# A two-layer gated cross-attention and mixture-of-experts kernel: second layer's key product moved behind the second batch's exponentials, activation table loads written as stages, orders of all four engines redrawn

**Profile.** How to read it: one execution, slowest core, us unless ns; L and a number is a source line. 1 busy time by engine, 2 the same in 40 slices (tenths; PEclk the granted TensorE clock), 3 DMA queues, 4 the chain that set the end, 5 groups by cost and what they waited for, 6 DMA issues and landing times.

```text
span 102.7 us, 1935 instructions; the slowest of 8 cores (99.9 to 102.7 us)
## 1 busy us (share of the span) xinstructions
PE 92.0 (90%) x618; PEld 61.5 (60%) x624; DVE 71.6 (70%) x252; ACT 63.4 (62%) x140; POOL 26.8 (26%) x56
## 2 busy tenths in 40 slices
PE   5979999948986999999999999999996999788991
PEld 2244574423542649325847488877795887378990
DVE  5288797949688596699984637868789641887531
ACT  4146339470397659976989797863488429595400
POOL 7349979808672004000000720420000000000000
PEclk9999999999999999999999999999999999999999
DMA  2899999999930000000000000000000000000001
GB/s 65 162 277 239 286 273 308 353 361 261 280 141 2 0 0 6 3 0 0 0 0 0 0 0 10 0 0 0 0 0 0 6 0 0 0 0 0 6 0 51
DMA packets 3433, 7.94 MB, mean 77 GB/s; under 512 B 544, under 2 KB 1472, under 8 KB 3296
## 3 DMA queue, kind: packets, MB, share of 16 engines
q1 hardware_dynamic: 3424, 7.82, 26.4%
HBM read 7.69 MB, written 0.13 MB: 76 GB/s over the span
## 4 chain that ended last, share of the span: by engine, by line
PE 55%; DMA 12%; ACT 9%; SPq 9%; DVE 8%; issue 5%; DVEq 0%; ACTq 0%
DMA W<-in_w 12%; PE bank L1021 10%; PE bank L1004 5%; PE bank L1093 4%; ACT L567 4%; PE bank L885 4%; PE bank L810 3%; PE bank L920 3%; PE bank L1066 2%; SPq L434 2%; SPq L438 2%; PE bank L896 2%; PE bank L909 2%; PE bank L814 2%; PE bank L946 2%
## 5 line engine op out<-in xcount | busy, mean ns | idle before, releaser
L1218 DVE TENSOR_REDUCE mx<-bank 128x16 f32<-128x512 f32 x18 | 12.0, 687 | 4.5 <-PE bank L814 3.4
L567 ACT ACT_TABLE_LOAD x9 | 11.5, 1283 | 0.2
L1021 PE MATMUL bank<-wdn,MID 128*128 128x256 f32 (+1 forms) x48 | 11.5, 382 | 0.1
L1021 PEld LDWEIGHTS bank<-wdn,MID 128*128 128x128 f32 (+1 forms) x48 | 8.8, 190 | 2.2 <-issue 0.8
L496 POOL TENSOR_SCALAR XN<-X,less_mean,rstd 128x128 f32<-128x128 f32 x18 | 8.9, 508 | 1.9 <-ACT rstd L580 1.7
L383 POOL TENSOR_SCALAR PX<-P 128x512 f32<-128x512 f32 x4 | 2.6, 658 | 24.9 <-DVE P L1286 22.9
L613 ACT ACTIVATE PT<-bank 128x512 f32<-128x512 f32 x16 | 8.3, 597 | 0.1
L1038 PE MATMUL bank<-idle 128*128 128x512 bf16 x21 | 7.1, 489 | 1.1 <-POOL idle L499 1.1
L810 PE MATMUL bank<-KR,QR 128*128 128x512 f32 x16 | 7.7, 511 | 0.1
L635 ACT ACTIVATE MID<-bank,bup 128x256 f32<-128x256 f32 (+1 forms) x12 | 5.2, 470 | 3.8 <-PE bank L1004 3.7
L1195 DVE BATCH_NORM_STATS2 stats<-bank 128x6 f32<-128x128 f32 x20 | 4.9, 290 | 3.6 <-PE bank L920 3.4
(11 more groups left out here) (193 smaller groups left out, 207.7 us busy)
## 6 DMA issues: line engine op xcount, KB each, us to landing
XBT<-in_x_t SPq DMA_DIRECT2D x4, 256.0 KB, 10.3
wdn<-in_w_down SPq DMA_DIRECT2D x1, 1024.0 KB, 15.3
W<-in_w SPq DMA_DIRECT2D x1, 848.0 KB, 12.0
X<-in_x SPq DMA_DIRECT2D x3, 256.0 KB, 7.5
wup<-in_w_up SPq DMA_DIRECT2D x1, 682.0 KB, 9.0
wdn<-in_w_dn SPq DMA_DIRECT2D x1, 576.0 KB, 16.8
wup<-in_w_up SPq DMA_DIRECT2D x1, 576.0 KB, 17.7
wdn<-in_w_tail SPq DMA_DIRECT2D x1, 384.0 KB, 16.3
```

What stands on the lines that cost most here:

```text
L567: act.preload_act_table_set(name)
L1021: ins = pe.matmul(bank[k][:, 2 * D * (g % 2):2 * D * (g % 2) + 2 * D], MID[0:rows_in, NF * g + f, 128 * j:128 * j + 128], wdn[0:rows_in, f ...
L1218: dve.tensor_reduce(mx[:, at, :], bank[k][:].rearrange("p (h k) -> p h k", h=H), AX_X, ALU.max)\
```

**Timings so far.**

- time before: 104.94 us, median of 3 runs (104.06 to 106.07)
- the profiled execution's own time: 104.49 us
- its span on the slowest core: 102.7 us (other cores 99.9 to 101.7)
- TensorE matmul busy: 92.0 us, 90%
- VectorE, ScalarE, GpSimd busy: 71.6, 63.4, 26.8 us
- ScalarE table loads within the span, after the first: 9 x 1283 ns, 11.5 us
- idle matmuls (L1038), which compute nothing: 21, 7.1 us
- granted TensorE clock: 1.0 of full speed throughout

**Reference program.**

```python
    def _L0_xattn_ref(query, key, value, key_padding_mask, Wq, bq, Wk, bk, Wv, bv, Wo, bo):
        import jax, jax.numpy as jnp
        import numpy as np
        B, S, E, H = (2, 256, 128, 16)
        DK = E // H
        b = query.shape[0]
        q = (query @ Wq.T + bq).reshape(b, -1, H, DK).transpose(0, 2, 1, 3)
        k = (key @ Wk.T + bk).reshape(b, -1, H, DK).transpose(0, 2, 1, 3)
        v = (value @ Wv.T + bv).reshape(b, -1, H, DK).transpose(0, 2, 1, 3)
        scores = jnp.einsum('bhqd,bhkd->bhqk', q, k) / np.sqrt(DK)
        mask = key_padding_mask[:, None, :, :] == 0
        scores = jnp.where(mask, -jnp.inf, scores)
        attn = jax.nn.softmax(scores, axis=-1)
        attn = jnp.where(mask, 0.0, attn)
        x = jnp.einsum('bhqk,bhkd->bhqd', attn, v)
        x = x.transpose(0, 2, 1, 3).reshape(b, -1, H * DK)
        return x @ Wo.T + bo
    def _L0_ffn_ref(x, Wr, br, W_up, b_up, W_down, b_down):
        import jax, jax.numpy as jnp
        import numpy as np
        B, S, H = (4, 256, 128)
        E = 8
        GS = 2
        NG = E // GS
        F = int(H * 4 * (2.0 / 3.0))
        b, s, h = x.shape
        n_tok = b * s
        k = n_tok // E
        xf = x.reshape(n_tok, h)
        logits = xf @ Wr + br
        Sm = jax.nn.softmax(logits, axis=-1)
        G_t, idx_t = jax.lax.top_k(Sm.T, k)
        G = G_t.T
        idx = idx_t.T
        tokens = xf[idx]
        group = jnp.arange(E) // GS
        Wu = W_up[group]
        bu = b_up[group]
        mid = jax.nn.silu(jnp.einsum('keh,ehf->kef', tokens, Wu) + bu)
        out = jnp.einsum('kef,efh->keh', mid, W_down) + b_down
        y = jnp.zeros_like(xf).at[idx].add(G[..., None] * out)
        return y.reshape(b, s, h)
    def _L1_xattn_ref(x, y, mask, ...):
        ...
    def _L1_ffn_ref(x, shared_up, shared_down, routed_up, routed_down, router_w):
        import jax, jax.numpy as jnp
        import numpy as np
        H_DIM, E_DIM = (128, 64)
        N_SHARED, N_ROUTED, TOP_K = (2, 16, 4)
        B, S = (4, 256)
        b, s, h = x.shape
        xt = x.reshape(-1, h)
        up_s = jnp.einsum('th,seh->tse', xt, shared_up)
        shared = jnp.einsum('tse,she->th', jax.nn.gelu(up_s, approximate=False), shared_down)
        probs = jax.nn.softmax(xt @ router_w.T, axis=-1)
        topk_p, topk_i = jax.lax.top_k(probs, TOP_K)
        gate = jnp.zeros_like(probs).at[jnp.arange(xt.shape[0])[:, None], topk_i].add(topk_p)
        up_r = jnp.einsum('th,reh->tre', xt, routed_up)
        act = jax.nn.gelu(up_r, approximate=False) * gate[:, :, None]
        routed = jnp.einsum('tre,rhe->th', act, routed_down)
        return (shared + routed).reshape(b, s, h)
    x = x + jnp.tanh(g_xattn[0]) * _L0_xattn_ref(_layernorm(x, axis=-1), ctx_1024, ctx_1024, mask_BxSxS2_if1, L0_xattn_Wq, L0_xattn_bq, L0_xattn_Wk, L0_xattn_bk, L0_xattn_Wv, L0_xattn_bv, L0_xattn_Wo, L0_xattn_bo)
    x = x + jnp.tanh(g_ffn[0]) * _L0_ffn_ref(_layernorm(x, axis=-1), L0_ffn_Wr, L0_ffn_br, L0_ffn_W_up, L0_ffn_b_up, L0_ffn_W_down, L0_ffn_b_down)
    x = x + jnp.tanh(g_xattn[1]) * _L1_xattn_ref(ctx_1024, _layernorm(x, axis=-1), mask_BxSxS2_ik0, L1_xattn_W_kv, L1_xattn_b_kv, L1_xattn_W_q, L1_xattn_b_q, L1_xattn_W_o, L1_xattn_b_o)
    x = x + jnp.tanh(g_ffn[1]) * _L1_ffn_ref(_layernorm(x, axis=-1), L1_ffn_shared_up, L1_ffn_shared_down, L1_ffn_routed_up, L1_ffn_routed_down, L1_ffn_router_w)
    return x
```

**Modification.**

`K:1:0` goes in TensorE's order from between the score blocks of batch 1 and `PV:0:0` to behind `SM:1:2`; the copy on VectorE and `KH:1:0` on GpSimd go back too, the latter with a wait of its own for the halved maxima of batch 1. Two new stages of ScalarE, `TN` and `TS`, load the exponential set or the Silu set if it isn't the one loaded; they stand in ScalarE's order at the start and before `EX:0:3`. The other stages of all four engines are placed anew. Silu stages stand in other groups (three, two and seven instead of two, two, two and six). The instructions that compute and their sizes stay; a few copies change between ScalarE and VectorE (`NT:0:0`, `QR`/`QT`).

```diff
--- before.py
+++ after.py
@@ -84,37 +84,37 @@
 
 ORDER = {
     "tensor": """
-        ID:4:10 LN:0:0 K:0:0 ID:7:3 Q:0:0 ID:6:3 ID:6:2 LN:0:1 SM:0:0 Q:0:1 SM:1:0 SM:2:0 WR:0:0 SM:3:0 LN:0:2
-        V:0:0 Q:0:2 NT:0:0 S:0:0 SH:0:0 WR:1:0 SM:0:1 SM:3:1 LN:0:3 SU:0:0 SM:2:1 SM:1:1 K:1:0 PV:0:0 OX:0:0
-        O:0:0 NT:0:1 S:0:1 SH:0:1 LN:0:4 Q:0:3 LN:1:0 SU:0:1 SM:0:2 UP0:0:0 PR:0:0 SM:3:2 SM:2:2 PR:2:0 SM:1:2
-        UP0:1:0 PR:1:0 PV:0:1 OX:0:1 NT:0:2 O:0:1 S:0:2 SH:0:2 WQ:1:0 Q:0:4 UP0:2:0 SU:0:2 PV:0:2 SM:0:3 SM:1:3
-        UP0:3:0 PR:3:0 SM:2:3 SM:3:3 OX:0:2 O:0:2 NT:0:3 S:0:3 SH:0:3 RK:0:0 DN:0:0 TT:0:0 SU:0:3 PV:0:3 TT:0:2
-        UP0:4:0 UP0:5:0 OX:0:3 O:0:3 UP0:6:0 UP0:7:0 DN:4:0 TT:0:1 DN:5:0 DN:1:0 TT:0:3 RT:0:0 UP0:8:0 DN:6:0
-        F1:0:0 UP0:9:0 UP0:10:0 KW:1:0 DN:2:0 UP0:11:0 DN:3:0 F2:0:0 DN:7:0 WR:2:0 Z:0:0 WR:3:0 Z:1:0 LN:2:0
-        V:1:0 XT2:0:1 SM:4:0 LN:2:1 ST:1:0 NT:1:0 SM:4:1 ST:1:1 NT:1:1 XT2:0:0 SH:1:0 SH:1:1 RX:0:0 SU:1:0
-        PV:1:0 SU:1:1 PV:1:1 RX:0:1 O:1:0 O:1:1 ID:6:4 LN:3:0 LN:3:1 UP1:0:0 UP1:1:0 TG:0:0 UP1:0:1 SG:0:0
-        SG:1:0 TG:0:1 UP1:1:1 UP1:2:1 SG:0:1 DN1:0:0 DN1:2:1 UP1:2:0 DN1:0:1 SG:1:1 DN1:2:0 DN1:1:0 DN1:1:1""",
+        ID:4:10 ID:6:2 K:0:0 LN:0:0 ID:6:3 Q:0:0 ID:7:3 LN:0:1 SM:0:0 Q:0:1 SM:1:0 SM:2:0 WR:0:0 SM:3:0 LN:0:2
+        V:0:0 Q:0:2 NT:0:0 S:0:0 SH:0:0 WR:1:0 SM:0:1 SM:1:1 LN:0:3 SU:0:0 PV:0:0 SM:2:1 SM:3:1 OX:0:0 O:0:0
+        NT:0:1 S:0:1 SH:0:1 LN:0:4 Q:0:3 LN:1:0 SU:0:1 SM:0:2 SM:1:2 K:1:0 PV:0:1 PR:0:0 SM:2:2 SM:3:2 OX:0:1
+        O:0:1 NT:0:2 S:0:2 SH:0:2 Q:0:4 WQ:1:0 UP0:0:0 SU:0:2 SM:0:3 SM:3:3 PR:1:0 SM:2:3 SM:1:3 UP0:1:0 PR:3:0
+        PV:0:2 PR:2:0 UP0:2:0 NT:0:3 OX:0:2 S:0:3 O:0:2 SH:0:3 RK:0:0 UP0:4:0 TT:0:0 SU:0:3 PV:0:3 OX:0:3 RT:0:0
+        UP0:3:0 O:0:3 DN:0:0 DN:4:0 TT:0:1 UP0:6:0 UP0:5:0 DN:1:0 TT:0:2 UP0:7:0 UP0:8:0 TT:0:3 UP0:9:0 DN:6:0
+        F1:0:0 DN:2:0 UP0:10:0 UP0:11:0 KW:1:0 DN:3:0 F2:0:0 DN:5:0 DN:7:0 WR:2:0 Z:0:0 Z:1:0 WR:3:0 V:1:0
+        LN:2:0 SM:4:0 XT2:0:0 ST:1:0 NT:1:0 LN:2:1 SH:1:0 SM:4:1 ST:1:1 NT:1:1 SU:1:0 PV:1:0 SH:1:1 XT2:0:1
+        RX:0:0 O:1:0 SU:1:1 PV:1:1 RX:0:1 O:1:1 ID:6:4 LN:3:0 UP1:0:0 UP1:1:0 LN:3:1 TG:0:0 SG:1:0 SG:0:0
+        UP1:0:1 UP1:1:1 TG:0:1 UP1:2:0 DN1:0:0 DN1:2:0 SG:0:1 SG:1:1 DN1:1:0 UP1:2:1 DN1:1:1 DN1:2:1 DN1:0:1""",
     "scalar": """
-        RS:0:0 GT:0:0 XT:0:0 RS:0:1 QR:0:0 QT:0:0 XT:0:1 RS:0:2 QR:0:1 QT:0:1 XT:0:2 QR:0:2 RS:0:3 QT:0:2 EX:0:0
-        EX:1:0 EX:2:0 EX:3:0 SU:0:0 XT:0:3 RS:0:4 NT:0:1 RS:1:0 EX:0:1 EX:1:1 EX:2:1 EX:3:1 RE:0:0 QR:0:3 XT:1:0
-        QT:0:3 SU:0:1 PR:0:0 PR:2:0 PR:1:0 UP0:0:0 UP0:1:0 NT:0:2 RS:1:1 EX:0:2 EX:1:2 EX:2:2 EX:3:2 QR:0:4
-        SU:0:2 QT:0:4 PR:3:0 UP0:2:0 UP0:3:0 NT:0:3 EX:0:3 RS:1:2 EX:1:3 EX:2:3 EX:3:3 RE:1:2 RK:0:0 TT:0:0
-        SU:0:3 TT:0:2 UP0:4:0 UP0:5:0 RS:1:3 RE:3:3 TT:0:1 UP0:6:0 UP0:7:0 TT:0:3 UP0:8:0 RT:0:0 UP0:9:0
-        UP0:10:0 UP0:11:0 KW:1:0 BD:0:0 BD:1:0 RS:2:0 RS:2:1 XT:2:0 XT2:0:1 XT:2:1 NT:1:0 NT:1:1 XT2:0:0 EX1:0:0
-        EX1:0:1 SU:1:0 SU:1:1 RS:3:0 RS:3:1 GA:0:0 XT:3:0 GA:0:1 UP1:0:0 XT:3:1 UP1:1:0 GL:0:0 UP1:0:1 UP1:1:1
-        UP1:2:1 UP1:2:0""",
+        TN:0:0 TS:1:0 TS:2:0 TS:3:0 TS:0:0 RS:0:0 GT:0:0 RS:0:1 XT:0:0 QR:0:0 TN:1:0 TN:3:0 QT:0:0 XT:0:1 RS:0:2
+        QR:0:1 QT:0:1 XT:0:2 NT:0:0 RS:0:3 EX:0:0 EX:1:0 EX:2:0 EX:3:0 XT:0:3 SU:0:0 RS:0:4 NT:0:1 RS:1:0 EX:0:1
+        EX:1:1 EX:2:1 EX:3:1 RE:0:0 QR:0:3 SU:0:1 XT:1:0 PR:0:0 NT:0:2 RS:1:1 EX:0:2 EX:1:2 EX:2:2 EX:3:2 QT:0:4
+        SU:0:2 PR:1:0 UP0:0:0 PR:3:0 UP0:1:0 PR:2:0 UP0:2:0 NT:0:3 TN:2:0 EX:0:3 EX:1:3 EX:2:3 RS:1:2 EX:3:3
+        RK:0:0 RE:1:2 TT:0:0 SU:0:3 UP0:3:0 UP0:4:0 RS:1:3 RE:3:3 UP0:5:0 TT:0:1 UP0:6:0 TT:0:2 UP0:7:0 TT:0:3
+        RT:0:0 UP0:8:0 UP0:9:0 UP0:10:0 UP0:11:0 KW:1:0 BD:0:0 BD:1:0 RS:2:0 XT:2:0 RS:2:1 XT2:0:0 NT:1:0 XT:2:1
+        EX1:0:0 NT:1:1 SU:1:0 EX1:0:1 XT2:0:1 SU:1:1 RS:3:0 GA:0:0 RS:3:1 XT:3:0 GA:0:1 UP1:0:0 XT:3:1 UP1:1:0
+        UP1:0:1 UP1:1:1 UP1:2:0 UP1:2:1 GL:0:0""",
     "vector": """
-        LS:0:0 SC:0:0 TH:0:0 LS:0:1 K:0:0 M0:0:0 KR:0:0 LS:0:2 SM:0:0 SM:1:0 SM:2:0 WR:0:0 SM:3:0 M0:0:1 NM:0:0
-        LS:0:3 NT:0:0 V:0:0 WR:1:0 SM:0:1 SM:3:1 LS:0:4 SM:2:1 M1:0:0 K:1:0 SM:1:1 NM:0:1 WG:0:0 LS:1:0 R0:0:0
-        RM:0:0 M0:0:2 XT:0:4 RP:0:0 PG:0:0 SM:0:2 SM:3:2 CM:0:0 SM:2:2 SM:1:2 NM:0:2 WG:0:1 LS:1:1 R0:0:1 M0:0:3
-        CM:1:0 WQ:1:0 CM:2:0 SM:0:3 SM:1:3 WG:0:2 SM:2:3 SM:3:3 NM:0:3 CM:3:0 LS:1:2 R0:0:2 RM:1:2 RP:1:2 PK:0:0
-        WG:0:3 LS:1:3 CS:0:0 R0:0:3 RM:3:3 RP:3:3 CS:0:1 CS:0:2 RL:0:0 CS:0:3 FL:0:0 PK:1:0 CS:1:0 CS:1:1 CS:1:2
-        CS:1:3 RL:1:0 FL:1:0 G0:0:0 BD:0:0 WR:2:0 BD:1:0 LS:2:0 XB:0:0 LS:2:1 LA:2:0 WR:3:0 XB:1:0 LA:2:1 SM:4:0
-        NM:1:0 V:1:0 SM:4:1 NM:1:1 WG:1:0 WG:1:1 LS:3:0 GM:0:0 LS:3:1 GM:0:1 LA:3:0 GN:0:0 LA:3:1 GN:0:1 GA:0:0
-        GA:0:1 TG:0:0 SG:0:0 TG:0:1 SG:1:0 SG:0:1 SG:1:1 FA:0:0 FA:1:0""",
+        LS:0:0 LS:0:1 SC:0:0 M0:0:0 K:0:0 KR:0:0 LS:0:2 TH:0:0 SM:0:0 SM:1:0 SM:2:0 WR:0:0 SM:3:0 M0:0:2 NM:0:0
+        LS:0:3 M0:0:1 QR:0:2 M0:0:3 QT:0:2 V:0:0 WR:1:0 SM:1:1 SM:0:1 LS:0:4 WG:0:0 SM:2:1 SM:3:1 M1:0:0 NM:0:1
+        LS:1:0 R0:0:0 RM:0:0 XT:0:4 RP:0:0 QT:0:3 K:1:0 SM:0:2 SM:1:2 WG:0:1 PG:0:0 SM:2:2 SM:3:2 NM:0:2 LS:1:1
+        R0:0:1 CM:0:0 QR:0:4 SM:0:3 SM:3:3 WQ:1:0 SM:2:3 SM:1:3 CM:1:0 NM:0:3 WG:0:2 CM:2:0 CM:3:0 LS:1:2 R0:0:2
+        RM:1:2 RP:1:2 PK:0:0 CS:0:0 WG:0:3 LS:1:3 R0:0:3 RM:3:3 RP:3:3 CS:0:1 CS:0:2 RL:0:0 CS:0:3 FL:0:0 PK:1:0
+        CS:1:0 CS:1:1 CS:1:2 RL:1:0 CS:1:3 FL:1:0 G0:0:0 BD:0:0 BD:1:0 LS:2:0 WR:2:0 LA:2:0 XB:0:0 LS:2:1 WR:3:0
+        SM:4:0 NM:1:0 LA:2:1 XB:1:0 SM:4:1 NM:1:1 V:1:0 WG:1:0 LS:3:0 GM:0:0 WG:1:1 LA:3:0 GN:0:0 LS:3:1 GM:0:1
+        LA:3:1 GN:0:1 GA:0:0 TG:0:0 GA:0:1 SG:0:0 TG:0:1 SG:1:0 SG:1:1 SG:0:1 FA:0:0 FA:1:0""",
     "gpsimd": """
-        LA:0:0 CM:0:0 LA:0:1 BO:0:0 C4:0:0 LA:0:2 XB:0:0 KH:0:0 KR:0:1 WO:0:0 LA:0:3 XB:0:1 XB:0:2 XB:0:3 KH:1:0
-        LA:0:4 LA:1:0 KR:0:2 PX:0:0 KR:0:3 PX:0:2 PX:0:1 WO:1:0 PX:0:3 WD:0:0""",
+        LA:0:0 C4:0:0 LA:0:1 KH:0:0 CM:0:0 LA:0:2 WO:0:0 BO:0:0 KR:0:1 XB:0:0 LA:0:3 XB:0:1 XB:0:2 LA:0:4 KR:0:2
+        LA:1:0 KH:1:0 XB:0:3 KR:0:3 PX:0:0 WO:1:0 PX:0:1 WD:0:0 PX:0:3 PX:0:2""",
 }
 
 def schedule(engine):
@@ -539,6 +539,8 @@
                 elif name == "KH" and a == 0:
                     key_heads(pool)
                 elif name == "KH":
+
+                    pool.wait_ge(nm_done, nm_at[(0, 1)] + 1)
                     key_heads1(pool)
                 elif name == "WO" and a == 0:
                     pool.wait_ge(w_in[PROJECT], 16)
@@ -710,6 +712,10 @@
                     t = column(3, b)
                     act.activation(p1[:, b, 0:R1], bank[MAX1[b]][:, D:D + R1], ACT.Exp, bias=nb1[:, b:b + 1],
                                    scale=rstd[:, t:t + 1], accum_out=s1[:, b:b + 1]).then_inc(e1_done[b], 1)
+                elif name == "TN":
+                    tables("natural_log_exp_and_others")
+                elif name == "TS":
+                    tables("silu_and_others")
                 elif name == "GL":
                     tables("gelu_and_others")
                 elif name == "UP1":
```

**Effect.** The kernel now needs 0.69% more time.

The kernel with the change takes 105.28 us (median of 15 runs, 104.92 to 105.55) against 104.50 us for the kernel before (15 runs, 104.03 to 106.07). The ratio is 1.0069, with a 95% interval of 1.0046 to 1.0093: slower by 0.7%, clear of the noise and within 2%. The profiled execution took 105.38 us.

The account below looks back on a forecast made before the run. The prediction took TensorE's order to bound the kernel where the change acts. It summed 104.94 - 1.36 - 0.3 - 0.7 + 0.5 = 103.1 us, 8 times in 10 between 101.3 and 105.2 us.

Parts of the forecast that it names:

- The redrawn orders: All engines' new orders elsewhere in the kernel: can give or take about 1 us, with nothing entered in the sum.
- The wait for the weights: TensorE standing at layer two's key product until 22.57 us for the last weights: 1.36 us gained by moving the product.
- TensorE's other idle time between 20 and 30 us: The other 0.85 us of TensorE's idle in that stretch, of which 0.3 us was counted as gained.
- Fewer table changes in the middle: Grouped Silu stages take two table changes, 2.56 us, off ScalarE's middle; 0.7 us counted as gained.
- Loads at the start: Two table loads moved to the start delay ScalarE's first statistics by 0.74 us; 0.5 us counted lost, layer one's key copy included.
- The other side: Late start and new waits in the redrawn orders eat the whole gain: 105.3 us; no separate chance given.

**Why the prediction was wrong.**

**The cause.** The change holds one gain and two losses. Layer two's key product alone, moved in the kernel before, gave 102.64 us where the kernel before took 104.59 us beside it: a gain of 1.9 to 2.0 us. The redrawn orders took that back and more. Two query copies moved from ScalarE to VectorE cost 1.3 us: with them back, the changed kernel took 104.00 instead of 105.28 us. The new order from batch 3's scores to the end of layer one's expert part costs 1.7 us: with the old order there it took 103.59 us. With both undone it took 102.64 us, the time of the key product alone, so the two together cost 2.6 us. A gain of 1.9 us and a loss of 2.6 us leave the 0.7 to 0.8 us by which the medians (104.50 and 105.28 us) stand apart.

**The wait for the weights (counted 1.36, with 0.3 for TensorE's other idle time between 20 and 30 us): right in direction, under-sized.** The key product alone gave 1.9 to 2.0 us. The wait was 1.36 us on the slowest core only, 0.39 us on one other and not seen on six. What else went lay behind VectorE operations that ran long beside GpSimd's. On the slowest core GpSimd's spread of the key product ran beside a VectorE operation that took 0.99 instead of 0.23 us, and a mask copy began inside a later GpSimd product and took 1.21 instead of 0.44 us. TensorE waited 0.70 and 1.06 us behind them, and 0.25 and 0.17 us with the product moved. These 1.34 us and the 1.36 us are the 2.7 us by which that core's span fell. The mask copy was slow on six of eight cores, and on five of these TensorE's matmuls hadn't stood for the weights at all, so it isn't a consequence of that wait; which of the moved pieces of work freed it was not run. TensorE's idle 2.21 us between 20 and 30 us on the slowest core were the wait for the weights and, for the most part, the 0.70 us, of which 0.45 us went (counted 0.3). The 0.89 us that went at the mask copy lie behind 30 us and were not in the sum.

**The redrawn orders ("give or take about 1 us"): this is the step that failed.** They were given a mean of nothing and a width of 1 us, without a look at one of them, and cost 2.6 us together (1.3 and 1.7 us one by one). The diff shows the first loss plainly: two copies of 512 columns go to VectorE, between two mask copies and ahead of the values. They take 0.75 us each there, in a stretch (10 to 20 us) where VectorE was already busy 8.50 of 10 us in the kernel before, and ScalarE 5.35. TensorE's next product needs the bank that they read, and waited 1.16 us for it. The second loss lies where TensorE was busy 9.75 of 10 us (50 to 60 us). The prediction read that as a stretch with nothing to give; it had something to lose.

**Fewer table changes in the middle (counted 0.7 gained): not found.** The first group has three Silu stages, so one pair of loads left the middle. But the sixth up product's Silu then stands behind a further load, and TensorE waited 0.2 us for hidden values. With the two losses undone, which keeps two loads at the start and two fewer in the middle, the changed kernel took 102.64 us, and the kernel before with only the key product moved, and its loads where they were, took 102.64 us as well. With the Silu stages in groups of four, two and six, the same count of loads and all else as in the change, the time was 104.98 us, which the intervals don't part from 105.28. So the 2.56 us that left ScalarE's middle bought nothing that shows. The Trainium skill, "ScalarE: Activation LUTs", section "What ACT_TABLE_LOAD costs", puts 2.66 us on a switch, a load and a drain behind it. This case's trace differs: the load took 1283 ns, and the next activation began 0.01 us after it (38.20 + 1.28, then 39.49 us). The measurement decides.

```profile
39.49 0.84 ACT L635 ACTIVATE MID<-bank,bup 128x256 f32<-128x256 f32 x2
```

**Loads at the start (counted 0.5 lost): not found either.** ScalarE's first statistics came 0.77 us later, as forecast (0.74), but TensorE's first score product started at 8.98 us against 9.22 us. Other orders at the start changed with them, so the loads' own cost stays open, and a small loss there and a small gain in the middle could hide each other in the two times of 102.64 us.

**The middle (from batch 3's scores to the end of layer one's expert part).** What in it costs 1.7 us is none of the three things that were changed singly. TensorE's waits on other engines in it, 0.4, 0.3 and 0.2 us, sum to 0.9 us; with the old order the same view shows none. Moving the up product that waited longest gave 105.48 us: its wait went to the next product. Putting a ready down product into that wait gave 105.85 us: a new wait stood some nine microseconds later, where the product was now missing. The old order has both, since it spreads its four early hidden chunks and down products over all of these waits. Putting the Silu groups back gave 104.98 us. That this spread as a whole is the cause is an inference from these moves; shown is only that the order as a whole costs 1.7 us.

**The other side.** As the strongest way to the other side the prediction named a late start and new waits in the redrawn orders that eat the gain whole, at 105.3 us, and 105.28 us was measured. Its direction was right, and its number is luck in part: it counts a late start, which doesn't show, and starts from 104.94 us, where 15 runs of the kernel before had a median of 104.50 us. It was taken for the unlikely case because no stage of the new orders had been priced. The range ended at 105.2 us, just below the result.

**What to carry to other kernels.**

A wait that is seen on the slowest core has to be looked up on every core before it is priced, and so has the work that goes with it on the other engines: here their meetings cost the slowest core as much (1.34 us) as the wait did (1.36 us). Where a diff redraws the order of every engine, compare the stages that change their engine with the busy shares of the two engines at that time, and give the redrawing a price of its own. A wait of TensorE between chains of dependent stages wasn't mended here by moving one stage: the wait turned up at the next stage, or where the moved work was missing.

**What the hardware showed that was not expected.**

A VectorE copy with scalar operation (32 x 512, int32 to bf16) took 0.42 to 0.44 us alone and 1.21 us where it began 0.12 us into a GpSimd product of 1.05 us: it ended 0.28 us after GpSimd did (29.68 + 1.21 = 30.89 against 30.61 us). In the changed kernel it took 0.85 us where it began 0.6 us ahead of the end of a GpSimd operation, and ended 0.26 us after it. Both fit a copy that is held until GpSimd is done, and not one that is slowed in proportion. The Trainium skill says this in "SBUF — State Buffer", section "Who interferes with whom": VectorE in a two-port mode contends with GpSimd, whichever comes first has the ports for its whole instruction, and the other waits. The trace agrees with the waiting in these numbers; which mode the copy ran in it doesn't show.

A wait on one DMA differed from core to core (1.36 us on one, 0.39 us on one, none seen on six), and so did the meetings of VectorE and GpSimd behind it; the cores' spans differed by 2.8 us. With the product that needed the DMA moved, and its copy and spread with it, they lay within 1.0 us of each other.
